# A recurrent layer in one ratio: mixes folded into split weights, value products on VectorE, two normalizations on ScalarE, and a new order

## The chip, the cores and the metric

The kernel runs on one core of one Trainium2 chip. The time is the device time of one execution in microseconds, from runs that compute all outputs. Lower is better.

## The reference, cut to what matters

The program is a small language model for 8 sequences of 1024 tokens with 128 channels: a lookup of embeddings, a recurrent layer, a fixed nibble layer, attention and a mixture of experts. The change touches the first part only:

```python
h = take(weight, tokens)
x = layernorm(h)                       # x1
h1 = layernorm(x) * ln1_g + ln1_b;  hh = h1 shifted by one token
xk = h1 * mix_k + hh * (1 - mix_k)     # xv, xr likewise
k, v, r = xk @ Wk.T, xv @ Wv.T, xr @ Wr.T
# per token t, with carried aa, bb, pp:
ww = first + k;  p = max(pp, ww);  e1 = exp(pp - p);  e2 = exp(ww - p)
y = (e1 * aa + e2 * v) / (e1 * bb + e2)
p2 = max(pp + w, k);  e1b = exp(pp + w - p2);  e2b = exp(k - p2)
aa, bb, pp = e1b * aa + e2b * v,  e1b * bb + e2b,  p2
x = x + (sigmoid(r) * y) @ Wo.T                           # x2
h2 = layernorm(x) * ln2_g + ln2_b;  fk, fr = mixes of h2 with h2 shifted
x = x + sigmoid(fr @ Fr.T) * (relu(fk @ Fk.T) ** 2 @ Fv.T)
h = h + x;  h = h + layernorm(h)                          # nibble layer adds nothing else here
X = layernorm(h)                                          # input of attention
```

## The kernel before, in words

The work of the five engines is written out by hand, one instruction queue for each engine, with semaphores between them. `stage_rwkv` is the first of five stages, and the next one starts when all engines have left it. The later stages (attention, routing, experts, combination) are the same text before and after.

A batch is one sequence: 1024 tokens, held either as eight tiles of 128 tokens by 128 channels or, turned, as channels by 1024 tokens. Three batches are in work at once. `step(f, b, e)` does the *front* of batch f (gather, x1, k, v, r, the scans, y, x2), the *back* of batch b = f - 1 (the squared-ReLU part, `hB`, `fk`, `hidden`, `rk`) and the *end* of batch e = f - 2 (the nibble normalization and the input `X_tok` of attention). There are ten steps: two at the start, a loop, and two at the end without a front. Each engine runs its own `step`, in the order in which it is written.

On VectorE (DVE) `ln_stats` computes mean and variance of eight tiles (8 `bn_stats`, 8 `bn_aggr`, one addition), GpSimd (POOL) raises the variance to the power -0.5 in `rstd`, and `ln_apply` subtracts and multiplies, again on DVE in eight instructions of 128x128. `front_mix` and `back_mix` form the mixes with the shifted tokens (`dif`, `xk`, `xv`, `xr`, `fk`, `fr`). TensorE (PE) turns tiles with `turn` (eight 128x128 transposes) and multiplies with `wide` (two matmuls of 128x512; all data is float32, and the profile has two records for each of these matmuls, so one `wide` is x4). ScalarE (ACT) copies k and v out of PSUM (`ks`, `vs`), takes the four exponentials of `front_args`, the sigmoids and `squared_relu`, which reads one of the four hidden blocks from PSUM, so that `hidden_block` 2 and 3 wait for blocks 0 and 1 to be read. POOL also gathers the embeddings of the next batch by eight indirect DMAs and makes the two value products:

```python
pool.tensor_tensor(value_in, e2b[:, :], vs[:, :], ALU.mult)
pool.tensor_tensor(value_now, e2[:, :], vs[:, :], ALU.mult)
```

`wide(B0, w_fv, hidden)` gives the last products of the back (`kv_done`); `back_gate` waits for them. In `step` of PE they stand ahead of the multiplication of y by `w_o` (`wo_done`), for which `front_out` waits. SyncE sets 32 buffers in DRAM to their first values once x1 of the second batch is there.

## Time and profile before

| | |
|---|---|
| median of 3 runs | 3614.41 us (3611.62 to 3616.30) |
| the profiled execution | 3618.43 us, span 3616.7 us |
| `stage_rwkv` | from 0 to 635.3 us of the span (end of the last `X_tok`) |
| busy in the whole span | PE 2689.3, DVE 2480.4, ACT 1590.7, POOL 1303.7 us |

PE is TensorE, DVE VectorE, ACT ScalarE, POOL GpSimd. The span is the time between the first and the last instruction of the profiled execution. A time of a stage is read from the starts of instructions in it. The tiles of the first stage begin with `s_` in the profile; `ACC` there is the scratch buffer that holds `x2`, `emb_kept`, `emb_x2` and `hidden`.

### The profile page before, as it was taken

The page shows a single profiled execution, that of the slowest core. Times are in us where ns is not written, and L with a number is a line of the kernel's source. Part 1 is how long each engine was busy: PE and PEld are TensorE (multiplying, and loading weights), DVE is VectorE, ACT ScalarE, POOL GpSimd, SP SyncE. Part 2 cuts the span into 40 slices and gives each one's busy share as a digit, 9 for nine tenths or more (in the row PEclk, how much of TensorE's full clock was granted, in tenths as well). Part 3 has the DMA queues.
Part 4 walks back from the last instruction along what each step waited for, and adds up shares of the span by engine and source line. Part 5 has one row for each costly group of instructions (what it writes and reads, how often), then busy time and mean ns, then how long its engine had stood idle before and what let it go on. Part 6 is the DMA issues. An engine that isn't in the chain of part 4 may idle for free. (4 is left out here: it accounts for less than half of the span.)

```text
span 3616.7 us, 54648 instructions
## 1 busy us (share of the span) xinstructions
PE 2689.3 (74%) x15709; PEld 1186.3 (33%) x15709; DVE 2480.4 (69%) x4649; ACT 1590.7 (44%) x2723; POOL 1303.7 (36%) x1924
## 2 busy tenths in 40 slices
PE   1554454599999999998968999999998996554352
PEld 1222222133333333333312334334333332433231
DVE  6888996677777777776628777777777772688124
ACT  1332232055555555555633555555555555332110
POOL 4443432333423332333212333433333321265563
PEclk7677677599999999999977999999999998676675
DMA  0600000100101101001000110100101100000336
GB/s 22 198 6 6 6 6 0 59 27 28 45 27 37 36 19 49 32 28 45 10 26 30 45 37 28 45 33 31 45 22 42 35 20 5 14 18 9 88 97 161
DMA packets 138036, 137.21 MB, mean 38 GB/s; under 512 B 39612, under 2 KB 104154, under 8 KB 137729
## 3 DMA queue, kind: packets, MB, share of 16 engines
q1 hardware_dynamic: 127488, 122.28, 10.6%
q0 software_dynamic: 10240, 11.25, 1.1%
q8 instruction: 142, 2.33, 0.3%
q14 instruction: 166, 1.35, 0.1%
HBM read 79.44 MB, written 63.05 MB: 39 GB/s over the span
## 5 line engine op out<-in xcount | busy, mean ns | idle before, releaser
L1224 ACT ACTIVATE s_pt<-s_scoreT 128x512 f32<-128x512 f32 x2048 | 1111.1, 596 | 862.9 <-PE s_scoreT L1335 715.3
L985 DVE TENSOR_REDUCE s_mg<-s_score 128x32 f32<-128x1024 f32 x1024 | 1241.8, 1223 | 357.2 <-PE s_score L1297 334.0
L1342 PE MATMUL s_psV<-s_pt,s_v_aug 128*64 128x512 f32 x4096 | 1074.2, 601 | 1.3 <-ACT s_oT L1208 0.9
L1297 PE MATMUL s_score<-s_ka,s_qa 96*64 96x512 bf16 x4096 | 652.8, 398 | 109.4 <-DVE s_mg L985 71.1
L1335 PE MATMUL s_scoreT<-s_qa,s_ka 99*64 99x512 bf16 x4096 | 651.0, 388 | 47.7 <-ACT s_pt L1224 38.6
L888 POOL TENSOR_TENSOR s_mg<-s_mg,s_mx 128x512 f32<-128x512 f32 x64 | 67.0, 1047 | 1172.0 <-DVE s_mx L992 1172.0
L1335 PEld LDWEIGHTS s_scoreT<-s_qa,s_ka 99*64 99x64 bf16 x4096 | 227.1, 110 | 627.1 <-ACT s_pt L1224 455.7
L1342 PEld LDWEIGHTS s_psV<-s_pt,s_v_aug 128*64 128x64 f32 x4096 | 293.2, 138 | 187.9 <-ACT s_oT L1208 17.9
L1297 PEld LDWEIGHTS s_score<-s_ka,s_qa 96*64 96x64 bf16 x4096 | 235.3, 112 | 353.4 <-DVE s_mg L985 135.0
L1593 POOL DMA_INDIRECT slot_x<-s_rows,s_slot_b x128 | 129.1, 1008 | 116.9 <-DVE s_slot_b L1711 77.6
L1906 POOL DMA_INDIRECT pair_y<-s_ye,s_xe x128 | 125.1, 977 | 73.3 <-issue 37.8
L434 ACT ACTIVATE s_hB<-s_psB,s_vecs 128x1024 f32<-128x1024 f32 x8 | 9.6, 1206 | 314.4 <-PE s_psB L473 314.4
L881 POOL TENSOR_TENSOR s_mg<-s_mg 128x256 f32<-128x256 f32 (+4 forms) x320 | 125.6, 393 | 56.6 <-issue 20.2
L1278 PE MATMUL s_misc<-s_w_tm,s_xT 128*64 128x384 f32 x512 | 115.3, 532 | 31.5 <-DVE s_qkv L1020 30.0
L200 POOL TENSOR_TENSOR s_rs<-s_veps,s_exponent 128x8 f32<-128x8 f32 x24 | 41.0, 1706 | 242.6 <-DVE s_veps L276 242.6
L881 POOL TENSOR_TENSOR s_sq<-s_sq 128x256 f32<-128x256 f32 (+3 forms) x256 | 109.3, 427 | 36.9 <-issue 0.9
L473 PE MATMUL s_psB<-ident,s_fk 128*128 128x128 f32 x64 | 15.7, 428 | 143.7 <-DVE s_fk L280 143.7
L1961 DVE TENSOR_TENSOR s_gT<-s_sg,s_psH 128x256 f32<-128x256 f32 x32 | 13.5, 422 | 157.2 <-ACT s_sg L1951 157.2
L1020 DVE TENSOR_TENSOR s_qkv<-s_misc,s_b_tm 128x384 f32<-128x384 f32 x128 | 71.1, 556 | 64.9 <-PE s_misc L1278 64.6
L984 DVE TENSOR_REDUCE s_all_low<-s_score 128x1 f32<-128x32 f32 x64 | 12.3, 192 | 147.6 <-PE s_score L1297 147.6
L853 POOL TENSOR_TENSOR s_parts<-s_qk,s_parts 128x1024 bf16<-128x1024 f32 x32 | 68.2, 2130 | 109.5 <-ACT s_parts L1204 109.5
L478 PE MATMUL s_psB<-s_fk,s_w_fk 128*128 128x512 f32 x128 | 74.7, 726 | 41.6 <-DVE s_fk L288 41.4
(264 smaller groups left out, 3485.5 us busy)
## 6 DMA issues: line engine op xcount, KB each, us to landing
parts_dram<-s_parts SPq DMA_DIRECT2D x32, 768.0 KB, 3.3
s_ka<-parts_dram SPq DMA_DIRECT2D x128, 96.0 KB
s_qa<-parts_dram SPq DMA_DIRECT2D x128, 96.0 KB
slot_x<-s_empty SPq DMA_DIRECT2D x16, 516.0 KB, 7.0
s_xe<-slot_x SPq DMA_DIRECT2D x32, 258.0 KB, 2.8
pair_y<-s_empty SPq DMA_DIRECT2D x16, 512.0 KB, 6.9
s_ka<-parts_dram SPq DMA_DIRECT2D x128, 64.0 KB
s_qa<-parts_dram SPq DMA_DIRECT2D x128, 64.0 KB
```

The source lines that it names most:

```text
L478: last = pe.matmul(dst[:, bass.ts(h, HALF)], w, src[:, bass.ts(h, HALF)], start=start, stop=stop)
L853: pool.tensor_tensor(parts[:, 1, :], qk32[:, :], parts[:, 0, :], ALU.subtract)
L881: pool.tensor_tensor(tile[:, :, 0:width], tile[:, :, 0:width], tile[:, :, width:2 * width], ALU.add)
L985: dve.tensor_reduce(mg[s % 2][:, i, :], score[:, i % 2, :, :].rearrange("p b n -> p (b n)").rearrange("p (g n) -> p g n", g=GROUPS), AX.X, ...
L1020: dve.tensor_tensor(qkv[:, j, :], misc[:, 0:3 * D], b_tm[:, :], ALU.add).then_inc(misc_free, 1)
L1224: act.activation(pt[:, h, i % 2, :], scoreT[:, h, :], ACT.Exp, scale=SCALE).then_inc(exp_done, 1)
L1278: last = pe.matmul(misc[c * TILE:(c + 1) * TILE, 0:3 * D], xT[:, bass.ts(2 * j + c, TILE)], w_tm[:, :], start=True, stop=True)
L1297: last = pe.matmul(score[c * TILE:(c + 1) * TILE, i % 2, half, :], qa[r][0:KROWS, h, bass.ts(2 * t + c, TILE)], ka[r][0:KROWS, h, bass.ts( ...
L1335: last = pe.matmul(scoreT[c * TILE:(c + 1) * TILE, h, :], ka[p][:, h, bass.ts(2 * t + c, TILE)], qa[p][:, h, bass.ts(th, HALF)], start=Tru ...
L1342: last = pe.matmul(psV[h * VW:(h + 1) * VW, :], v_aug[p][:, t, h, :], pt[:, h, i % 2, :], start=(t == 0), stop=(t == TPB - 1))
L1593: pool.indirect_dma_start(out=slot_x, out_offset=bass.IndirectOffsetOnAxis(ap=slot_b[:, k, j:j + 1], axis=0), in_=rows[k][:, j, :], in_off ...
L1906: pool.indirect_dma_start(out=pair_y, out_offset=bass.IndirectOffsetOnAxis(ap=xe[r][:, u, D:ROW].bitcast(I32), axis=0), in_=ye[r][:, u, :] ...
```

## The change

**One ratio.** Numerator and denominator of y are divided by e1: y = (aa + q v) / (bb + q) with q = exp(first + k - pp), whose argument is clamped at 60. So `front_args` has one clamp, ACT takes three exponentials for a batch, and DVE has one addition where it had a multiplication and an addition. The two value products are made on DVE.

**Split weights.** The mixes for k, v, r and fr are no longer formed. Each of the four weights is split once, at the start, into `w_now` (weight times mix) and `w_prev` (the rest), and `shifted` multiplies the tokens by the one and the shifted tokens by the other into the same PSUM bank: four matmuls of 128x512 where there were two. `fk` is still mixed on DVE.

**Normalizations.** `x1` and `X_tok` are computed on ACT (`normalize`, eight activations of 128x128 with scale and bias from memory), for which POOL also makes `nb` = -mean times rstd. The nibble layer is h * (1 + rstd) + nb in eight instructions in place.

**Order.** DVE takes the statistics of the next embeddings late in a step (`emb_stats(f + 1)`, behind `back_gate`), begins with `front_norm`, and forms the arguments of the exponentials ahead of `back_mix`. ACT takes the exponentials ahead of all four blocks of `squared_relu`; PE has the front's projections ahead of the hidden blocks.

The diff, cut to its core (the POOL arithmetic of `rstd_emb` is the one that stood in `step` with a product for `nb` behind it; the first part is POOL and the statistics of DVE):

```diff
+                def step(f, b, e, emb_next=True):
                     if e is not None:
                         rstd(LN_ATT, e + 1)
+                        pool.tensor_tensor(nb[LN_ATT][:, :], nmean[LN_ATT][:, :], rs[LN_ATT][:, :],
+                                           ALU.mult).then_inc(rstd_ready[LN_ATT], 1)
                     if f is not None:
 
                         wait_apart(pool, x1_ready, f + 1, preset)
+                        pool.drain()
                         pool.tensor_copy(emb_kept, emb[:, :, :])
                         pool.drain()
-                        if gather_next:
+                        if emb_next:
+                            pool.wait_ge(nrm_ready, f + 1)
                             gather(f + 1)
-
-                        pool.wait_ge(exp_ready, 4 * f + 2)
-                        pool.tensor_tensor(value_in, e2b[:, :], vs[:, :], ALU.mult).then_inc(values_ready, 1)
-                        pool.wait_ge(exp_ready, 4 * f + 4)
-                        pool.tensor_tensor(value_now, e2[:, :], vs[:, :], ALU.mult).then_inc(values_ready, 1)
+                            rstd_emb(f + 1)
                         rstd(LN_X2, f + 1)
+                        pool.sem_inc(rstd_ready[LN_X2], 1)
                     if b is not None:
                         rstd(LN_NIB, b + 1)
+                        pool.tensor_tensor(nb[LN_NIB][:, :], nmean[LN_NIB][:, :], rs[LN_NIB][:, :], ALU.mult)
+                        pool.tensor_scalar(rs[LN_NIB][:, :], rs[LN_NIB][:, :], 1.0, None,
+                                           ALU.add).then_inc(rstd_ready[LN_NIB], 1)
                     if f is not None:
 
                         pool.tensor_tensor(emb_x2, emb_kept, x2, ALU.add).then_inc(sum_ready, 1)
...
+                for k, (w, mix) in enumerate(MIXED):
+                    dve.tensor_scalar(w_now[:, k, :], w[:, :], vec(mix), None, ALU.mult)
+                dve.drain()
+                for k, (w, mix) in enumerate(MIXED):
+                    last = dve.tensor_tensor(w_prev[:, k, :], w[:, :], w_now[:, k, :], ALU.subtract)
+                last.then_inc(w_ready, 1)
...
                         dve.bn_aggr(mv[n][:, j, :], stats[n][:, j, :])
                     dve.drain()
+                    dve.tensor_scalar(nmean[n][:, :], mv[n][:, :, 0], -1.0, None, ALU.mult)
                     dve.tensor_scalar(veps[n][:, :], mv[n][:, :, 1], LN_EPS, None, ALU.add).then_inc(var_ready[n], 1)
...
+                def emb_stats(f):
+                    dve.wait_ge(gathered, (f + 1) * (16 * TPB))
+                    ln_stats(LN_EMB, of(emb))
```

The rest of DVE, ACT and PE, without most of the lines that go (they stand in the functions above):

```diff
                     dve.drain()
-                    dve.tensor_scalar(e1[:, :], dif[:, :], 0.0, None, ALU.max).then_inc(arg_ready, 1)
-                    dve.tensor_scalar(e2[:, :], dif[:, :], 0.0, None, ALU.min).then_inc(arg_ready, 1)
+                    dve.tensor_scalar(ratio[:, :], ratio[:, :], RATIO_MAX, None, ALU.min).then_inc(arg_ready, 1)
 
                 def front_wkv(f):
 
...
+                    dve.wait_ge(exp_ready, 3 * f + 3)
+                    dve.tensor_tensor(den[:, :], bb[:, 0:SEQ], ratio[:, :], ALU.add)
+                    dve.drain()
+                    dve.reciprocal(den[:, :], den[:, :])
+                    dve.wait_ge(kv_copied, 2 * f + 2)
+                    dve.tensor_tensor(value_in[:, :], e2b[:, :], vs[:, :], ALU.mult)
+                    dve.tensor_tensor(num[:, :], ratio[:, :], vs[:, :], ALU.mult)
+                    dve.drain()
+                    dve.tensor_tensor_scan(aa[:, 1:SEQ + 1], e1b[:, :], value_in[:, :], 0.0, ALU.mult, ALU.add)
                     dve.wait_ge(gate_ready, f + 1)
-                    dve.tensor_tensor(xk[:, :], xk[:, :], gate[:, :], ALU.mult)
-                    dve.drain()
-                    dve.tensor_tensor(y[:, :], xv[:, :], xk[:, :], ALU.mult).then_inc(y_ready, 1)
+                    dve.tensor_tensor(den[:, :], den[:, :], gate[:, :], ALU.mult)
+                    dve.drain()
+                    dve.tensor_tensor(num[:, :], num[:, :], aa[:, 0:SEQ], ALU.add)
+                    dve.drain()
+                    dve.tensor_tensor(y[:, :], num[:, :], den[:, :], ALU.mult).then_inc(y_ready, 1)
...
                     dve.wait_ge(hB_ready, b + 1)
                     dve.tensor_tensor(difB[:, :], hB[:, 1:SEQ + 1], hB[:, 0:SEQ], ALU.subtract)
                     dve.drain()
-                    mixed(fk, difB, hB, FMIXK, mixB_ready)
-                    mixed(fr, difB, hB, FMIXR, mixB_ready)
+                    dve.scalar_tensor_tensor(out=fk[:, :], in0=difB[:, :], scalar=vec(FMIXK), in1=hB[:, 0:SEQ],
+                                             op0=ALU.mult, op1=ALU.add).then_inc(mixB_ready, 1)
...
                     dve.wait_ge(rstd_ready[LN_NIB], b + 1)
-                    ln_apply(LN_NIB, of(nrmB), lambda j: H_tok[:, b * TPB + j, :], rs[LN_NIB])
-                    dve.drain()
-                    dve.tensor_tensor(h, h, nrmB, ALU.add)
+                    for j in range(TPB):
+                        h = H_tok[:, b * TPB + j, :]
+                        dve.tensor_scalar(h, h, rs[LN_NIB][:, j:j + 1], nb[LN_NIB][:, j:j + 1], ALU.mult, ALU.add)
                     dve.drain()
...
+                def step(f, b, e, emb_next=True):
+                    if f is not None:
+                        front_norm(f)
                     if e is not None:
                         end_attention(e)
                     if b is not None:
                         back_norm(b)
                     if f is not None:
-                        front_norm(f)
-                    if e is not None:
-                        end_out(e)
+                        front_args(f)
                     if b is not None:
                         back_mix(b)
                     if f is not None:
-                        front_mix(f)
-                        front_args(f)
                         front_wkv(f)
                     if b is not None:
                         back_gate(b)
                     if f is not None:
+                        if emb_next:
+                            emb_stats(f + 1)
                         front_out(f)
                     if b is not None:
                         back_nibble(b)
 
...
+                def normalize(n, dst, src):
+                    for j in range(TPB):
+                        last = act.activation(dst(j), src(j), ACT.Identity, bias=nb[n][:, j:j + 1], scale=rs[n][:, j:j + 1])
+                    return last
...
                 def step(f, b, e):
+                    if f is not None:
+                        act.wait_ge(rstd_ready[LN_EMB], f + 1)
+                        if b is not None:
+                            act.wait_ge(var_ready[LN_X2], f)
+                        normalize(LN_EMB, lambda j: x1[:, j, :], lambda j: emb[:, j, :]).then_inc(x1_ready, 1)
+                        act.wait_ge(nrm_T, f + 1)
+                        act.activation(hT[:, 1:SEQ + 1], F0[:, :], ACT.Identity, bias=vec(LN1B),
+                                       scale=vec(LN1G)).then_inc(h_ready, 1)
+                        act.wait_ge(proj, 3 * f + 1)
+                        act.activation(ks[:, :], F1[:, :], ACT.Copy).then_inc(kv_copied, 1)
+                    if e is not None:
+                        act.wait_ge(rstd_ready[LN_ATT], e + 1)
+                        normalize(LN_ATT, lambda j: X_tok[:, e * TPB + j, :], lambda j: H_tok[:, e * TPB + j, :])
                     if b is not None:
                         act.wait_ge(nrmB_T, b + 1)
                         act.activation(hB[:, 1:SEQ + 1], B0[:, :], ACT.Identity, bias=vec(LN2B),
                                        scale=vec(LN2G)).then_inc(hB_ready, 1)
...
+                        for k, buf in enumerate((e1b, e2b, ratio)):
+                            act.wait_ge(arg_ready, 3 * f + k + 1)
+                            act.activation(buf[:, :], buf[:, :], ACT.Exp).then_inc(exp_ready, 1)
                         act.wait_ge(proj, 3 * f + 2)
                         act.activation(vs[:, :], F0[:, :], ACT.Copy).then_inc(kv_copied, 1)
                     if b is not None:
-                        squared_relu(1, b)
+                        squared_relu(0, b)
                     if f is not None:
                         act.wait_ge(proj, 3 * f + 3)
                         act.activation(gate[:, :], F1[:, :], ACT.Sigmoid).then_inc(gate_ready, 1)
...
                     if b is not None:
+                        squared_relu(1, b)
                         squared_relu(2, b)
                         squared_relu(3, b)
                         act.wait_ge(fr_done, b + 1)
...
+                def shifted(dst, k, h):
+                    wide(dst, w_now[:, k, :], h[:, 1:SEQ + 1], stop=False)
+                    return wide(dst, w_prev[:, k, :], h[:, 0:SEQ], start=False)
+
                 def step(f, b, e):
+                    if f is not None:
+                        pe.wait_ge(nrm_ready, f + 1)
+                        turn(F0, nrm).then_inc(nrm_T, 1)
+                        pe.wait_ge(h_ready, f + 1)
+                        shifted(F1, TO_K, hT).then_inc(proj, 1)
                     if b is not None:
                         pe.wait_ge(nrmB_ready, b + 1)
                         turn(B0, nrmB).then_inc(nrmB_T, 1)
                     if f is not None:
-                        pe.wait_ge(nrm_ready, f + 1)
-                        turn(F0, nrm).then_inc(nrm_T, 1)
+                        shifted(F0, TO_V, hT).then_inc(proj, 1)
+
+                        pe.wait_ge(kv_copied, 2 * f + 1)
+                        shifted(F1, TO_R, hT).then_inc(proj, 1)
                     if b is not None:
...
+                        pe.wait_ge(mixB_ready, b + 1)
+                        for j in range(HID // P):
+                            hidden_block(j, b)
                         pe.wait_ge(relu_out, 4 * b + 3)
-                        wide(B1, w_fr[:, :], fr).then_inc(fr_done, 1)
+                        shifted(B1, TO_FR, hB).then_inc(fr_done, 1)
```

In the order of **DVE** in the loop, between the normalization of the back and the scan of `bb`, before (`s_dif` and `s_x...` are the mixes, `s_e` the two clamped arguments):

```order
L358 TENSOR_TENSOR s_rk<-s_hB 128x1024
L288 SCALAR_TENSOR_TENSOR s_fk<-s_rk,s_vecs,s_hB 128x1024
L288 SCALAR_TENSOR_TENSOR s_fr<-s_rk,s_vecs,s_hB 128x1024
L300 TENSOR_TENSOR s_dif<-s_hT 128x1024
L288 SCALAR_TENSOR_TENSOR s_xk<-s_dif,s_vecs,s_hT 128x1024
L288 SCALAR_TENSOR_TENSOR s_xv<-s_dif,s_vecs,s_hT 128x1024
L288 SCALAR_TENSOR_TENSOR s_xr<-s_dif,s_vecs,s_hT 128x1024
L308 ISA
L309 SCALAR_TENSOR_TENSOR s_pp<-s_decay,s_ks 128x1024
L312 SCALAR_TENSOR_TENSOR s_e1b<-s_pp,s_decay 128x1024
L314 TENSOR_TENSOR s_e2b<-s_ks,s_pp 128x1024
L316 SCALAR_TENSOR_TENSOR s_dif<-s_ks,s_vecs,s_pp 128x1024
```

and now, where `s_ratio` is the argument of the one exponential:

```order
L297 TENSOR_SCALAR s_fk<-ACC,s_mv,s_rs 128x128 x8
L314 ISA
L315 SCALAR_TENSOR_TENSOR s_pp<-s_decay,s_ks 128x1024
L318 SCALAR_TENSOR_TENSOR s_e1b<-s_pp,s_decay 128x1024
L320 TENSOR_TENSOR s_e2b<-s_ks,s_pp 128x1024
L322 SCALAR_TENSOR_TENSOR s_ratio<-s_ks,s_vecs,s_pp 128x1024
L325 TENSOR_SCALAR s_ratio<-s_ratio 128x1024
L362 TENSOR_TENSOR s_rk<-s_hB 128x1024
L364 SCALAR_TENSOR_TENSOR s_fk<-s_rk,s_vecs,s_hB 128x1024
```

The difference and the three mixes of the front and one mix of the back are gone, and the arguments now stand ahead of what is left of the back's mixing.

On **PE** in the loop, the front's projections and the hidden blocks before (`F0`, `F1`, `B0`, `B1` are the four PSUM buffers):

```order
L478 MATMUL s1_psB1<-s1_fk,s1_w_fk 128x512 x2
L498 ISA
L478 MATMUL s1_psF1<-s1_xk,s1_w_k 128x512 x2
L500 REGISTER_ALU
L478 MATMUL s1_psF0<-s1_xv,s1_w_v 128x512 x2
L478 MATMUL s1_psB0<-s1_fk,s1_w_fk 128x512 x2
L505 REGISTER_ALU
L507 ISA
L478 MATMUL s1_psF1<-s1_xr,s1_w_r 128x512 x2
L484 ISA
L478 MATMUL s1_psB1<-s1_fk,s1_w_fk 128x512 x2
```

and now:

```order
L490 MATMUL s1_psF1<-s1_hT,s1_w_now 128x512 x2
L490 MATMUL s1_psF1<-s1_hT,s1_w_prev 128x512 x2
L510 REGISTER_ALU
L485 MATMUL s1_psB0<-ident,s1_fk 128x128 x8
L490 MATMUL s1_psF0<-s1_hT,s1_w_now 128x512 x2
L490 MATMUL s1_psF0<-s1_hT,s1_w_prev 128x512 x2
L515 ISA
L490 MATMUL s1_psF1<-s1_hT,s1_w_now 128x512 x2
L490 MATMUL s1_psF1<-s1_hT,s1_w_prev 128x512 x2
L490 MATMUL s1_psB1<-s1_fk,s1_w_fk 128x512 x2
L490 MATMUL s1_psB0<-s1_fk,s1_w_fk 128x512 x2
L496 ISA
```

Each projection of the front is now two rows, and all of them stand ahead of the first hidden block; the turn of the back's tokens stands behind the projection to k.

## Rows read from the trace of the kernel before

**Rows 1.** Windows, one step: us; busy PE, PEld, DVE, ACT, POOL; granted clock; DMA share, GB/s.

```profile
254.40:326.40 72.00, 34.44 (x90) 18.05 (x89) 64.67 (x135) 20.93 (x21) 29.17 (x22) 0.72 0.03 7
```

**Rows 2.** Tile s_xk: minimum/median/maximum ns, first and last start.

```profile
L328 DVE TENSOR_TENSOR s_xk<-s_e,s_bb x8: 3092/3105/3171, 51.8 to 547.9; 128x1024 f32<-128x1024 f32 x8
L330 DVE TENSOR_TENSOR s_xk<-s_xk,s_e x8: 1226/3216/3217, 55.1 to 551.1; 128x1024 f32<-128x1024 f32 x8
L332 DVE RECIPROCAL s_xk<-s_xk x8: 6552/6552/6554, 56.4 to 554.4; 128x1024 f32<-128x1024 f32 x8
...
L343 DVE TENSOR_TENSOR s_e<-s_xv,s_xk x8: 1226/1226/1227, 68.9 to 566.9; 128x1024 f32<-128x1024 f32 x8
```

**Rows 3.** Timeline of DVE, steady step: start us, us, engine, line, operation.

```profile
284.81 1.22 DVE L348 TENSOR_TENSOR ACC<-s_x,s_psF 128x1024 f32<-128x1024 f32 x1 [2.72 <-PE s_psF L522]
...
288.77 1.22 DVE L374 TENSOR_TENSOR H_tok<-ACC,s_psB 128x1024 f32 x1
...
304.75 2.13 DVE L280 TENSOR_SCALAR s_xk<-s_emb,s_mv,s_rs_ln 128x128 f32<-128x128 f32 x8
...
321.54 2.29 DVE L309 TENSOR_TENSOR_SCAN s_pp<-s_decay,s_ks 128x1024 f32<-128x1024 f32 x1 [0.99 <-ACT s_ks L444]
...
328.21 0.68 DVE L320 TENSOR_SCALAR s_e<-s_dif 128x1024 f32<-128x1024 f32 x1
330.33 2.29 DVE L325 TENSOR_TENSOR_SCAN s_bb<-s_e1b,s_e2b 128x1024 f32<-128x1024 f32 x1 [1.43 <-ACT s_e2b L455]
```

**Rows 4.** Timeline of POOL, steady step.

```profile
296.80 1.84 POOL L207 TENSOR_TENSOR s_rs<-s_veps,s_exponent 128x8 f32<-128x8 f32 x1
...
303.06 1.73 POOL L200 TENSOR_TENSOR s_rs<-s_veps,s_exponent 128x8 f32<-128x8 f32 x1
```

**Rows 5.** Line groups to 420 us: POOL gathers.

```profile
L193 POOL DMA_INDIRECT s_emb<-in_emb,s_ids_b x56 | 63.0, 1124 | 20.6 <-issue 20.6
```

**Rows 6.** Timeline of PE, steady step.

```profile
262.26 3.78 PE L478 MATMUL s_psB<-s_fr,s_w_fr 128*128 128x512 f32 x4 [5.24 <-ACT ACC L429]
...
281.02 3.76 PE L522 MATMUL s_psF<-s_w_o,s_e 128*128 128x128 f32 x16 [7.29 <-DVE s_e L343]
...
325.44 3.60 PE L478 MATMUL s_psB<-s_fk,s_w_fk 128*128 128x512 f32 x8
```

**Rows 7.** Timeline of ACT, steady step.

```profile
327.00 1.28 ACT L455 ACT_TABLE_LOAD   x1
328.29 1.06 ACT L455 ACTIVATE s_e1b<-s_e1b 128x1024 f32<-128x1024 f32 x1
...
332.10 1.00 ACT L427 ACTIVATE ACC<-s_psB 128x1024 f32<-128x1024 f32 x1
...
334.13 1.01 ACT L427 ACTIVATE ACC<-s_psB 128x1024 f32<-128x1024 f32 x1
```

**Rows 8.** Line groups of ACT, whole span, shapes apart.

```profile
L438 ACT ACTIVATE s_hT<-s_psF,s_vecs 128x1024 f32<-128x1024 f32 x8 | 9.6, 1205 | 30.2 <-PE s_psF L473 30.2
...
L446 ACT ACTIVATE s_vs<-s_psF 128x1024 f32<-128x1024 f32 x8 | 8.2, 1023 | 5.8 <-PE s_psF L478 5.8
...
L1745 ACT ACTIVATE s_std<-s_std 128x8 f32<-128x8 f32 x8 | 1.7, 208 | 41.2 <-DVE s_std L1621 41.2
```

**Rows 9.** Tile s_hB: the mixing before fk.

```profile
L288 DVE SCALAR_TENSOR_TENSOR s_fk<-s_rk,s_vecs,s_hB x8: 1283/1284/1887, 93.3 to 596.1; 128x1024 f32<-128x1024 f32 x8
```

**Rows 10.** Timeline of DVE, last steps.

```profile
581.36 4.14 DVE L280 TENSOR_SCALAR s_fk<-H_tok,s_mv,s_rs 128x128 f32<-128x128 f32 x8 [1.75 <-POOL s_rs L200]
...
617.13 1.22 DVE L367 TENSOR_TENSOR s_rk<-s_gateB,s_psB 128x1024 f32<-128x1024 f32 x1 [18.52 <-PE s_psB L478]
```

**Rows 11.** Timeline of POOL, last steps.

```profile
581.29 2.34 POOL L237 TENSOR_TENSOR ACC<-ACC 128x1024 f32<-128x1024 f32 x1
```

**Rows 12.** Timeline of PE, a later stage.

```profile
3102.10 2.05 PE L1792 MATMUL s_psT<-s_w_s,s_gT 128*128 128x128 f32 x16 [1.93 <-DVE s_gT L1639]
...
3129.52 3.78 PE L1792 MATMUL s_psT<-s_w_s,s_gT 128*128 128x128 f32 x16 [1.80 <-DVE s_gT L1639]
```

144 lines of the change are left out of this document (51 added, 93 removed).

## The prediction, made before the changed kernel ran

> **What bounds the kernel now.** I read the windows view of one step first, then DVE's timeline over the same 72 us, then the other engines there, then the tiles whose price varies.
>
> One steady step takes 72.0 us, and DVE is busy for 64.7 of them, PE for 34, ACT for 21, POOL for 29 [rows 1]. The reader is to see that the rest is a few short waits of DVE: 1.0 for k, 1.4 for an exponential, 2.7 for the product of y with `w_o` [rows 3]. So DVE's instruction list is the step. It is also slowed: the same sum of 128x1024 costs 1.23 us in the first step and 3.22 in the others, and its neighbour 3.1 in all [rows 2]. These are the two instructions that run while POOL makes the value products. The gated products run from 68.9 to 566.9 us for eight batches [rows 2], 71.1 apart. Outside stand 68.9 us before the first y and 68.4 behind the last (stage end 635.3, the table above).
>
> **What goes and comes on DVE.** Gone in a step: four mixing instructions of the front and one of the back, `x1`, `X_tok`, one 128x1024 addition of the nibble layer, one clamp, one multiplication of 128x1024. Two value products come. Prices: a two-input instruction of 128x1024 is 1.23 alone [rows 2], 1.3 with the drain behind it; eight normalizations 2.05 (2.13 with the last one's end) [rows 3]; a mix 1.28 [rows 9]. The small `nmean` costs 0.1. What is left is 49 us, less than 54: DVE will no longer be busy all the time, and the step is set by a loop of waits through PE. I lay out that loop.
>
> **Stretch A, on DVE, from the last product of the back (`kv_done`) to `fk` written.** Gate product 1.2. Statistics of the next embeddings 2.75. x2 with its statistics 4.05 (in the trace 3.96 from the start of L348 to the start of L374 [rows 3], and `nmean`). The nibble sum with its statistics 4.05. `front_norm` 2.05. Then `end_attention` waits for POOL: behind the power, 1.8, POOL now has a drain and two small instructions. The chain with two powers and four small ones took 6.26 [rows 4], so a small one costs (6.26 - 1.84 - 1.73) / 4 = 0.7; the new wait chain is 1.8 + 2 x 0.7 = 3.2, of which `front_norm` hides 2.05: wait 1.1. `end_attention` itself: its eight instructions start together with POOL's 2.34 sum, as they did at 581.3 us, and took 4.14 there instead of 2.13 [rows 10, 11]; I take 4.14, and 2.75 for statistics. `back_norm` 2.05. The arguments 6.67 (five instructions: from 321.54 to the second clamp at 328.21 [rows 3]). `back_mix` 2.5. POOL's copy of the embeddings now falls into the arguments; a copy fell on a mix once and made it 1.89 instead of 1.28 [rows 9]: 0.6. Sum: 1.2 + 2.75 + 4.05 + 4.05 + 2.05 + 1.1 + 4.14 + 2.75 + 2.05 + 6.67 + 2.5 + 0.6 = 33.9.
>
> **Stretch B, on PE and ACT, from `fk` to `kv_done`.** Two `wide` at the full clock (2.4 GHz) are 3.60 with the last one's end, 0.2 of it, so one is 1.7; at half clock (1.2 GHz) one is 3.78 with the end, so 3.6 [rows 6]. Block 0: 1.7. A squared ReLU is 2.03 [rows 7], read 2.1 with the hand-over. ACT then loads the sigmoid's table, 1.29 (327.00 to 328.29 [rows 7]), makes `gate`, 1.0, and only then squares block 1, 2.1; so block 3 can start 1.7 + 2.1 + 1.3 + 1.0 + 2.1 = 8.2, with hand-overs 8.4, after `fk` and ends at 10.1. `fr` is doubled, 3.4, and waits for block 2 to be read, 10.4. Then Fv, four `wide`, 6.9. Sum 20.8 with the hand-overs.
>
> Beside B, DVE makes y: the scan of bb 2.4 (2.29 and a drain [rows 3]), the sum 1.3, reciprocal 6.5 [rows 2], two value products 2.45, the scan of aa 2.3, three products and sums 3.8: 18.7, so it ends 2 us before `kv_done` and costs nothing. If the sum behind bb stays at 3.1 because its operands and not POOL made it slow, y still ends at 20.5. That is the place where the contention removed from DVE is worth nothing by itself. `w_o` then runs on PE, 16 pieces of 128 columns in 2.05 at full clock [rows 12], under the gate product and the statistics (3.95).
>
> **Step: 33.9 + 20.8 = 54.7 us.**
>
> Covers. *k on ACT:* a turn is half of what `w_o` is at half clock (3.76 [rows 6]), 1.9; `hT` 1.2; k at half clock for four pieces of eight, 5.3; copy 1.0 [rows 8]; with hand-overs about 9.8 after `front_norm`; DVE has 1.1 + 4.14 + 2.75 + 2.05 = 10.0. If the clock rises later it shows up as a wait of up to 1.8. *ACT:* an activation of 128x1024 with scale and bias in memory takes 1.205, one without 1.023, one of 128x8 0.208 [rows 8]. A line between the last two gives 0.31 at 128 columns, with the 0.18 of the two operands 0.49; neighbours overlap a little, so I take 0.4, eight 3.2. Bounds are 0.2 (the smallest) and 1.2 (the largest) each, so 1.6 to 9.6. `x1` lies beside `front_norm` and the turn (slack 0.8 at 3.2). `X_tok` stands ahead of `hB` with 1.4 slack. At 0.6 each both would begin to cost, about 0.5 in a step. *The gather:* 12 us on POOL (63.0 + 20.6 over 56, eight times [rows 5]); it starts after the copy and is needed some 32 us later.
>
> **Head and tail.** To the first y, 68.9 now: two mixing instructions leave the path (2.5), a second `wide` at half clock joins it (3.6); a clamp goes (0.6), the multiplication and the slowed sum, 3.1 + 1.2 in this step, become one of 1.3 (-3.0); behind the reciprocal one instruction more (+1.3); POOL no longer runs beside the scan (some -1.5). About 66. Splitting the weights, eight instructions of 128x128, is done before the first embeddings are there. From the first y to the second: y 1.2, `w_o` at half clock 3.8, x2 4.05, `front_norm` 2.05 behind POOL's chain of 6.26 + 0.7 that began with the statistics (wait 1.9), turn, `hT`, k at half clock and its copy 11.5, arguments 6.7, mix 2.5, and the way to y 17.5: 51. Six steps of 54.7: 328.2. The tail: 68.4 now; Fv in front of `w_o` +2.1, `fr` doubled +2.2, POOL's longer chains +3.5, last `X_tok` on ACT +1.3, less two additions 2.5 and one `X_tok` 2.05: about 73.5. The empty wait of 18.5 there [rows 10] stays. Sum 66 + 51 + 328.2 + 73.5 = 518.7 against 635.3: -116.6. From the profiled execution, 3618.4 - 116.6 = 3501.8; that execution is 4.0 above the median of the runs (3614.4), so the median should be 3497.8, say 3498. Nothing in the later stages moves.
>
> **Where a page and the rows part.** From table load to the next activation the rows show 1.29 [rows 7]. The Trainium skill, "ScalarE: Activation LUTs", section "What ACT_TABLE_LOAD costs", adds a drain of about 1.38 to the 1.28 of each switch. By that rule the sum would be: stretch B 1.4 longer, the step 56.1, the run about 3508, an estimate by that page. The row decides, and the table switches stay two for a step; chance 0.02.
>
> **Rivals.**
>
> *The PE clock falls in the gaps* (0.18). B has gaps of 2 us and more in front of block 3, and 2.2 lie between k and the back's turn. A gap of 1.93 was followed by 16 pieces in 2.05, full clock; one of 1.80, with little work ahead of it, by the same in 3.78, half clock [rows 12]. So both happen. Losing one wide or two in B makes the step 57.3, with k late too 60: run 3514 to 3534. It would take the cover from k too. The Trainium skill says in "TensorE: Matmul & The Clock Gate", section "HAM oscillation", that gaps in PE's work send the clock down again; the trace agrees at one of these two gaps.
>
> *Slower than before* (0.02): the clock stays at 1.2 GHz through the whole step, since PE's work is now cut by waits. Every `wide` at 3.57: A grows by the wait for k, 1.8, B becomes 14.3 + 7.1 + 14.3 = 35.7, behind v and r at 7.1 each, which now end after `fk` (about 5): the step 77. The stage ends near 690 (six steps of 77, a tail of 110), the run near 3670. It decides from a step of about 74 on: 116.6 / 6 above 54.7. Against it: before, the clock rose in every step once PE had been at work for some microseconds.
>
> *Shifted operand* (0.05). No row shows a matmul that reads `hT` from its second column. Bounds: no price, or double (the next known price of a piece is that of half clock). Double makes the step 61.4, the run 3545; half as much more, 56.7 and about 3514. DVE's scans write from the same second column and take 2.29 like one another [rows 3], which speaks for no price; I take none.
>
> *The gather becomes the wait* (0.02). It has nearly 20 us of slack; the zeroing of buffers runs beside it once. Price then: some 10 us, once.
>
> *Faster than the sum* (0.11): POOL's sum and copy fall elsewhere (-2.6 in a step) and small POOL instructions cost 0.3: step near 52, run 3475 to 3485.
>
> *The forecast*, a step of 54 to 56.5, has 0.60: 3487 to 3514.
>
> **Numbers.** 3498; range 3476 to 3534, which leaves out the shifted operand at full price, the slow clock and a little at each end. A difference of 0.2%, 7 us, is what these runs can tell. Faster 0.96, same 0.01, slower 0.03.
>
> **What would show it.** The step should be 54 to 56.5 between two y; DVE should wait about 2 for `kv_done` and 1 for the nibble's rstd and nowhere else for over 1 us; the sum behind bb should take 1.23; eight `x1` about 3.2; block 3 should start 8.4 after `fk`. Wrong would be: a wait for k of over 2, half clock in B, or y ending after `kv_done`.

## The result, and the profile after

| | before | after |
|---|---|---|
| median of the runs | 3615.36 us (4 runs, 3611.62 to 3633.07) | 3502.33 us (4 runs, 3496.88 to 3509.74) |
| ratio, 95% interval | | 0.9693 [0.9669, 0.9716] |
| profiled execution: time, span | 3618.43, 3616.7 us | 3496.88, 3495.1 us |
| end of the last `X_tok` | 635.3 us | 526.85 us (523.66 + 3.19) |
| step, mean of the last six | 72.1 us | 56.5 us |

The change made the kernel 113 us faster; forecast were 117. One step, y to y, in the windows view (columns as in [rows 1]):

```profile
226.85:283.40 56.55, 38.05 (x104) 18.31 (x103) 48.82 (x116) 26.16 (x35) 25.84 (x24) 0.82 0.03 9
283.40:339.64 56.24, 38.09 (x106) 18.26 (x105) 49.18 (x116) 26.15 (x35) 26.18 (x24) 0.85 0.03 9
```

DVE is busy for 49 of 56.4 us, as worked out, and no longer all the time. Its timeline over one step (start us, us, engine, line, operation, and in brackets the idle time ahead of it with its releaser) answers to [rows 3]:

```profile
283.40 1.23 DVE L346 TENSOR_TENSOR s_y<-s_num,s_den 128x1024 f32<-128x1024 f32 x1
288.88 1.22 DVE L371 TENSOR_TENSOR s_rk<-s_gateB,s_psB 128x1024 f32<-128x1024 f32 x1 [4.26 <-PE s_psB L490]
...
292.60 1.21 DVE L352 TENSOR_TENSOR ACC<-s_x,s_psF 128x1024 f32<-128x1024 f32 x1
...
303.21 3.96 DVE L386 TENSOR_SCALAR H_tok<-H_tok,s_rs,s_nb  x8 [0.20 <-POOL s_rs L242]
...
309.83 2.14 DVE L297 TENSOR_SCALAR s_fk<-ACC,s_mv,s_rs 128x128 f32<-128x128 f32 x8
312.79 2.64 DVE L315 TENSOR_TENSOR_SCAN s_pp<-s_decay,s_ks 128x1024 f32<-128x1024 f32 x1 [0.82 <-ACT s_ks L448]
...
321.09 1.28 DVE L364 SCALAR_TENSOR_TENSOR s_fk<-s_rk,s_vecs,s_hB 128x1024 f32<-128x1024 f32 x1
322.29 2.29 DVE L330 TENSOR_TENSOR_SCAN s_bb<-s_e1b,s_e2b 128x1024 f32<-128x1024 f32 x1
324.73 1.23 DVE L333 TENSOR_TENSOR s_den<-s_bb,s_ratio 128x1024 f32<-128x1024 f32 x1
```

The reader is to see two waits: 4.26 for the last product of the back and 0.82 for k. The sum behind bb takes 1.23. The wait for the nibble's rstd is 0.20. PE, columns alike (the first two rows are from the step before, the others from the same step), answers to [rows 6]:

```profile
270.42 1.98 PE L490 MATMUL s_psB<-s_fk,s_w_fk 128*128 128x512 f32 x4 [0.52 <-ACT ACC L431]
274.79 3.05 PE L490 MATMUL s_psB<-s_fk,s_w_fk 128*128 128x512 f32 x4 [2.39 <-ACT ACC L431]
...
303.06 1.97 PE L485 MATMUL s_psF<-ident,s_den 128*128 128x128 f32 x8 [11.63 <-DVE s_den L297]
306.33 3.64 PE L490 MATMUL s_psF<-s_hT,s_w_now 128*128 128x512 f32 x4 [1.30 <-ACT s_hT L445]
...
322.43 7.13 PE L490 MATMUL s_psB<-s_fk,s_w_fk 128*128 128x512 f32 x12 [2.44 <-DVE s_fk L364]
331.95 1.98 PE L490 MATMUL s_psB<-s_fk,s_w_fk 128*128 128x512 f32 x4 [2.39 <-ACT ACC L431]
...
337.53 7.03 PE L490 MATMUL s_psB<-ACC,s_w_fv 128*128 128x512 f32 x16
```

Here the reader is to see how `wide` (x4) takes 1.7 at one place (7.03 for four of them, with the last one's end) and 3.0 to 3.6 at another, and gaps of 11.63, 2.44 and 2.39 ahead of such places. ACT in the same step and at its last `X_tok`, and POOL:

```profile
298.64 3.18 ACT L435 ACTIVATE s_x<-s_emb,s_nb,s_rs 128x128 f32<-128x128 f32 x8 [15.68 <-POOL s_nb L215]
...
312.65 3.17 ACT L435 ACTIVATE X_tok<-H_tok,s_nb,s_rs  x8
...
326.47 1.06 ACT L431 ACTIVATE ACC<-ACC 128x1024 f32<-128x1024 f32 x1
327.54 1.28 ACT L466 ACT_TABLE_LOAD   x1
328.83 1.02 ACT L466 ACTIVATE s_gate<-s_psF 128x1024 f32<-128x1024 f32 x1
329.75 1.02 ACT L429 ACTIVATE ACC<-s_psB 128x1024 f32<-128x1024 f32 x1
```

```profile
523.66 3.19 ACT L435 ACTIVATE X_tok<-H_tok,s_nb,s_rs 128x128 f32<-128x128 f32 x8 [21.69 <-POOL s_nb L225]
```

```profile
302.42 0.25 POOL L241 TENSOR_TENSOR s_nb<-s_nmean,s_rs 128x8 f32<-128x8 f32 x1
302.74 0.31 POOL L242 TENSOR_SCALAR s_rs<-s_rs 128x8 f32<-128x8 f32 x1
302.94 2.35 POOL L246 TENSOR_TENSOR ACC<-ACC 128x1024 f32<-128x1024 f32 x1
...
312.24 1.03 POOL L231 COPY ACC<-s_emb 128x1024 f32<-128x1024 f32 x1
```

**Where the 121.6 us between the two spans lie.** The stage gave 108.5 (635.3 to 526.8). The rest is not of the change: the first reduction of the attention's scores stands 108.5 earlier too, but the last one 121.3 earlier. The tile's rows, first of before, then of after (minimum/median/maximum ns, first and last start):

```profile
L985 DVE TENSOR_REDUCE s_mg<-s_score x1024: 1209/1225/1227, 682.8 to 2995.5; 128x32 f32<-128x1024 f32 x171
```

```profile
L993 DVE TENSOR_REDUCE s_mg<-s_score x1024: 1209/1224/1226, 574.3 to 2874.2; 128x32 f32<-128x1024 f32 x171
```

This stretch of unchanged code lasted 2312.7 and 2299.9 us here, and 2293.5 to 2316.2 over the twelve profiles below, 23 us apart. So one execution's total doesn't tell 10 us in the stage; the step and the start of that first reduction do. The table gives both.

A second place in unchanged code moves with the build. From the last write of `s_active` to the `IOTA` of a later stage it is 10.0 to 10.8 us in twelve of the fourteen profiles (2939.2 to 2949.6 in the changed kernel), but 22.6 in the run with values on POOL and 29.4 in the one with norms on DVE:

```profile
L1191 DVE TENSOR_TENSOR s_active<-s_gate x2: 160/160/161, 1745.9 to 2948.3; 128x1 int32<-128x1 f32 x2
L1574 POOL IOTA s_iota_i<- x1: 187/187/187, 2970.9 to 2970.9; 128x64 int32 x1
```

The pages of these two profiles have 178 and 179 packets on the instruction queue q14, the others 165 or 166. Their medians are longer by 11 and 16 us than the stage accounts for, so this is probably there in each execution of these two kernels. What causes it isn't shown.

### The profile page after: what moved, and what is told of

Same layout as the page of the kernel before. It is cut to its first block and busy times, and to the rows that moved or that the text cites. A ratio compares the mean times of both kernels' runs of the same rounds, so it can differ in the third digit from the quotient of the medians.

```text
span 3495.1 us, 54825 instructions
## 1 busy us (share of the span) xinstructions
PE 2715.0 (78%) x15830; PEld 1191.2 (34%) x15837; DVE 2356.8 (67%) x4505; ACT 1630.7 (47%) x2841; POOL 1255.4 (36%) x1940
## 5 line engine op out<-in xcount | busy, mean ns | idle before, releaser
L992 DVE TENSOR_REDUCE s_all_low<-s_score 128x1 f32<-128x32 f32 x64 | 12.2, 191 | 140.8 <-PE s_score L1305 140.8
L1928 PE MATMUL s_psX<-ident,s_xe 128*128 128x128 f32 x128 | 27.0, 349 | 102.1 <-DMA s_w<-in_w 102.0
L1207 ACT ACTIVATE s_qk<-s_misc,s_b_qk 128x512 f32<-128x512 f32 x64 | 44.0, 687 | 113.1 <-PE s_misc L1294 92.1
L485 PE MATMUL s_psF<-ident,s_den 128*128 128x128 f32 x64 | 15.7, 427 | 102.3 <-DVE s_den L297 102.3
```

## The experiments

Each is the changed kernel with the edit shown; "before, values" starts from the kernel before. Step: mean over the last six y to y. First reduction: its start in the profile. Ratio: to the kernel before on the same chip.

| edit | step | first reduction | median us | ratio, 95% |
|---|---|---|---|---|
| the kernel before | 72.1 | 682.8 | | |
| the changed kernel | 56.5 | 574.3 | 3502.3 | 0.9693 [0.9669, 0.9716] |
| gate later on ACT | 53.7 | 557.2 | 3480.9 | 0.9617 [0.9587, 0.9646] |
| gaps filled | 55.1 | 564.9 | 3498.2 | 0.9682 [0.9651, 0.9713] |
| statistics first | 54.5 | 562.1 | 3497.0 | 0.9671 [0.9645, 0.9697] |
| values on POOL | 56.4 | 575.0 | 3513.9 | 0.9714 [0.9687, 0.9741] |
| sum late | 60.6 | 599.8 | 3523.0 | 0.9762 [0.9736, 0.9788] |
| gaps filled, k warm | 54.8 | 562.1 | 3496.7 | 0.9669 [0.9642, 0.9695] |
| combined, sum late | 52.6 | 546.8 | 3472.1 | 0.9625 [0.9594, 0.9655] |
| before, values on DVE | 70.8 | 673.2 | 3605.2 | 0.9966 [0.9953, 0.9980] |
| combined, sum on POOL | 51.6 | 542.6 | 3467.7 | 0.9595 [0.9563, 0.9628] |
| combined, sum on DVE | 50.7 | 532.7 | 3461.3 | 0.9581 [0.9549, 0.9614] |
| norms on DVE | 61.2 | 601.8 | 3545.9 | 0.9817 [0.9786, 0.9848] |
| mixes on DVE | 61.6 | 607.7 | 3529.9 | 0.9781 [0.9748, 0.9814] |

**Gate later on ACT.**

```diff
-squared_relu(0, b); gate sigmoid; squared_relu(1..3, b)
+squared_relu(0..3, b); gate sigmoid
```

> The sigmoid of the front's gate (with its table load) stands on ScalarE behind the four squared ReLUs instead of behind the first. Theory: in the changed kernel the table load and the sigmoid, 2.3 us, stand in the chain from fk to the last product of the back (block 3 cannot start before the square of block 1), and the gap that they make also brings the half clock. Then the stretch from fk written to the last product falls from 22.5 to 19.5 or 20.5 us, DVE's wait for that product from 3.7 to 5.5 down to 1 to 2.5, the step from 56.5 to 53.5 to 54.5, and the run is 12 to 20 us shorter. Rival 1: the stretch is set by the clock alone and the gap merely moves: 56 or more for a step, under 4 us for the run. Rival 2: the gate comes too late for y: DVE waits for ScalarE in front of the product with the gate, and the step stays above 55.5.

The stretch from fk to the last product went from 23.0 to 20.4 on average over six steps, the step to 53.7, the first reduction 17.1 us earlier. In the ACT timeline the squares now follow each other and the table load comes last; on PE block 3 (start 266.50) waits 0.52 and not 2.39. ACT's rows, then PE's:

```profile
269.61 1.06 ACT L431 ACTIVATE ACC<-ACC 128x1024 f32<-128x1024 f32 x1
270.69 1.28 ACT L467 ACT_TABLE_LOAD   x1
271.98 1.02 ACT L467 ACTIVATE s_gate<-s_psF 128x1024 f32<-128x1024 f32 x1
```

```profile
258.87 7.11 PE L488 MATMUL s_psB<-s_fk,s_w_fk 128*128 128x512 f32 x12 [2.44 <-DVE s_fk L364]
266.50 1.98 PE L488 MATMUL s_psB<-s_fk,s_w_fk 128*128 128x512 f32 x4 [0.52 <-ACT ACC L431]
```

By the medians the run is 21 us shorter, a little more than was expected. The theory holds: the switch and the sigmoid stood in PE's chain. Neither rival does. What is left of the half clock is behind the gap of 2.44 ahead of block 0 (12 pieces in 7.11). In two steps of seven all of it runs at full clock, and the stretch is 19.3; against the 21.45 of the next run, whose clock is full too, the switch and the sigmoid by themselves are worth 2.2, and the rest of the 2.8 in the step is clock.

**Gaps filled.**

```diff
+if f is not None: wide(B1, w_fk[:, 0:P], hT[:, 0:SEQ])   # ahead of the wait for fk
 for j in range(4): hidden_block(j, b)
+    if j == 2: wide(F0, w_fk[:, 0:P], hT[:, 0:SEQ])
```

> Two products of 128x1024 whose results nothing reads are added in each step, one in front of the wait for fk, one behind the third hidden block, where PE has gaps of 2.4 us. The outputs stay the reference's. Theory: these gaps send the clock to half, and that costs 1.2 to 2 us of each step. Then the blocks 0 to 3 each take 1.7 to 1.8 us instead of up to 2.8, DVE's wait for the last product falls by 1 to 2 us, the step goes to 54.8 to 55.5 and the run is 6 to 10 us shorter. Rival: the half clock has another cause, or the time between the blocks is hand-over: the step stays at 56.5 or grows by what the added products push, up to 1.0, and the run is the same or up to 6 us longer.

PE's timeline in one step:

```profile
370.20 1.88 PE L490 MATMUL s_psB<-s_hT,s_w_fk 128*128 128x512 f32 x4
373.06 3.70 PE L490 MATMUL s_psB<-s_fk,s_w_fk 128*128 128x512 f32 x8 [0.98 <-DVE s_fk L364]
377.28 1.98 PE L490 MATMUL s_psB<-s_fk,s_w_fk 128*128 128x512 f32 x4 [0.52 <-ACT ACC L431]
379.10 1.88 PE L490 MATMUL s_psF<-s_hT,s_w_fk 128*128 128x512 f32 x4
381.66 1.98 PE L490 MATMUL s_psB<-s_fk,s_w_fk 128*128 128x512 f32 x4 [0.68 <-ACT ACC L431]
```

Every `wide` from 370 us to the last product takes 1.7, and the stretch from fk to the last product is 21.45 in each of the six steps, where it was 22.2 to 24.1. So the half clock behind the gaps cost 1.6 of the 23.0. The step fell by 1.3 and the first reduction came 9.4 earlier; of the run's time the intervals overlap, so that alone shows nothing (by the medians 4 us, where 6 to 10 were expected).

**Statistics first.** `emb_stats(f + 1)` stands ahead of `back_gate(b)`.

> The statistics of the next embeddings (2.75 us on DVE) stand in front of the gate product instead of behind it. Theory: DVE waits 3.7 to 5.5 us for the last product of the back, so they fit into that wait; w_o (2.05 on PE behind the last product) is then covered by the gate product alone (1.2), so 0.9 comes back. The step falls from 56.5 to 54.6 to 55.0, the run by 9 to 12 us, and the wait for the last product shows 1.0 to 2.7. Rival: the rows of the gather are not there yet, DVE waits for them in front of the statistics and the step stays at 56.5. Second rival: POOL's chain behind the statistics ends earlier and is worth nothing, but w_o at half clock (3.8) takes all of it back: step 56.4.

Step 54.5, first reduction 12.2 earlier: as the theory says, though the run's median fell by 5.4 only, where 9 to 12 were expected. DVE's wait for the last product is 1.66 in most steps, and 0.56 is left for `w_o`. PE's clock behaved alike in all steps here (22.8 for the stretch).

**Values on POOL.** The two products on POOL, behind its gathers.

> The two value products go back from VectorE to GpSimd; all else is the changed kernel. Theory of the prediction: the sum behind bb is slowed again from 1.23 to about 3.1 and the products take 2.3 to 2.5 each on POOL, but DVE has 2.45 less to do there and the end of y is covered by PE's stretch; the step stays within 0.5 of 56.5 and the run within 4 us. Rival: the collision of the two engines was a large part of the gain, its return makes y later than the last product: a step of 58 or more, a run at least 9 us longer.

Step and first reduction are the same (56.4, +0.7 us), as the theory says. The run's median is not: it rose by 11.5 us, where the theory allowed 4 and the rival asked for 9. The time isn't in this stage; in the profile, the way from `s_active` to the `IOTA` shown above is 12.2 longer. One part of the theory missed: the sum behind bb stayed at 1.23 in all batches but the first two and the last (2.88, 3.15 and 3.16, with the products beside it; the last has no gathers). First DVE's rows, then POOL's:

```profile
326.80 1.23 DVE L339 TENSOR_TENSOR s_den<-s_bb,s_ratio 128x1024 f32<-128x1024 f32 x1
328.10 6.55 DVE L341 RECIPROCAL s_den<-s_den 128x1024 f32<-128x1024 f32 x1
```

```profile
330.12 2.36 POOL L239 TENSOR_TENSOR s_value_in<-s_e2b,s_vs 128x1024 f32<-128x1024 f32 x1
332.44 2.36 POOL L240 TENSOR_TENSOR s_num<-s_ratio,s_vs 128x1024 f32<-128x1024 f32 x1
```

The gathers held the products back until the reciprocal ran, and beside it neither engine was slowed (6.55 and 2.36). So what this run shows is that the place of the products is worth nothing in the changed kernel, and not what a collision in each step would cost there.

**Before, values on DVE.** The kernel before with this one part of the change.

> The kernel before with one part of the change alone: the two value products on VectorE, behind the reciprocal, nothing on GpSimd in their place. Theory: the product of 3.1 and the sum of 3.2 were slow because GpSimd worked beside them; both fall to 1.23, which gives 3.9 back, the two products cost 2.6: the step goes from 72.0 to 70.7 and the run is 8 to 11 us shorter than before. Rival: they are slow by their operands: the step is 74.6 and the run 18 us longer.

The rows of the tile s_xk (ns as in [rows 2]):

```profile
L324 DVE TENSOR_TENSOR s_xk<-s_e,s_bb x8: 1224/1226/1227, 50.1 to 538.6; 128x1024 f32<-128x1024 f32 x8
L326 DVE TENSOR_TENSOR s_xk<-s_xk,s_e x8: 1224/1225/1226, 51.4 to 539.9; 128x1024 f32<-128x1024 f32 x8
```

Both instructions of [rows 2] fell from 3.1 and 3.2 to 1.23 with the same operands: POOL beside them had made them slow. The step fell by 1.3, the run to 0.9966 [0.9953, 0.9980], 12 us. This part alone, then, gives about a tenth of the change.

**Sum late.** POOL's sum for `emb_x2` waits for k of the next batch.

```diff
+pool.wait_ge(kv_copied, 2 * f + 1); pool.tensor_tensor(emb_x2, emb_kept, x2, ALU.add)  # ahead of the copy
-pool.tensor_tensor(emb_x2, emb_kept, x2, ALU.add)   # at the end of the step
```

In addition, DVE's x2 of the next batch waits for the sum.

> GpSimd's sum of x2 and the kept embeddings is made one step later, after k is copied, so that it no longer runs beside the eight normalizations of end_attention. Theory of a loop with two bounds: end_attention falls from 4.1 to 2.1, but k is ready at the same time as before, so DVE's wait for k grows by 2 (from 0.5 to 2.1 to 2.5 to 4), and the sum now slows the scan of pp and one argument by 0.5 to 2: the step stays at 56.5 to 58, the run is the same or up to 10 us longer. Rival: DVE's own list is the bound of this stretch: the step falls by 2 to 54.5 and the run by 12.

DVE's timeline, then POOL's:

```profile
319.20 2.14 DVE L390 TENSOR_SCALAR H_tok<-H_tok,s_rs,s_nb  x8 [0.20 <-POOL s_rs L247]
...
330.05 2.29 DVE L317 TENSOR_TENSOR_SCAN s_pp<-s_decay,s_ks 128x1024 f32<-128x1024 f32 x1 [3.92 <-ACT s_ks L452]
332.42 3.15 DVE L320 SCALAR_TENSOR_TENSOR s_e1b<-s_pp,s_decay 128x1024 f32<-128x1024 f32 x1
335.49 2.05 DVE L322 TENSOR_TENSOR s_e2b<-s_ks,s_pp 128x1024 f32<-128x1024 f32 x1
```

```profile
330.10 4.39 POOL L230 TENSOR_TENSOR ACC<-ACC 128x1024 f32<-128x1024 f32 x1 [3.83 <-ACT s_ks L452]
334.85 1.62 POOL L236 COPY ACC<-s_emb 128x1024 f32<-128x1024 f32 x1 [0.36 <-issue]
```

`end_attention` fell to 2.14, and the wait for k rose to 2.2 to 3.9: the loop with two bounds is right. But the step rose by 4.1 and not by up to 1.5. The sum began 0.05 behind the scan of pp and took 4.39, the scan kept its 2.29; then the next argument took 3.15 instead of 1.28 and, beside the copy, the one behind it 2.05 instead of 1.22. With the half clock behind a gap of 5.35 the stretch to the last product grew to between 23.3 and 24.4, 24.0 on average.

**Gaps filled, k warm.** Six more unread products of 128x1024 ahead of the turn.

> The two added products whose results nothing reads, as in the run that fills PE's gaps, and six more of them ahead of the turn of the normalized embeddings, where PE stands idle for 11.6 us in each steady step. The outputs stay the reference's. Theory: PE then comes to the turn and to k at full clock: k's four pieces of each half take 3.5 instead of 6.8, k is copied 3 to 4 us earlier, DVE's wait for k (0.6 to 2.1) is gone and the step falls from 54.9 to 53.8 to 54.3; the run is 3 to 7 us shorter than with the two alone, 12 to 16 shorter than the changed kernel. Rival: the added work ends too late (it takes 10.4 at full clock and 21 at half) and pushes the turn: the step is 57 or more. Second rival: the clock doesn't hold, k takes 6.8 as before, the step stays at 54.9.

The wait for k went to nothing, but the step fell by 0.3 only (54.8). Two things gave the rest back. The scan now starts first and the copy second, which puts the collision on the argument: 2.29 and 1.83 where it was 2.64 and 1.28. And in two of the six steps PE came late: the first half of v took 3.5 behind gaps of 3.11 and 2.87, so that the unread product ahead of `fk` was still running and block 0 began 1.3 behind `fk` (151.99 against 150.71); the stretch to the last product was 22.6 there and 21.45 in the other four. k's first half still took 3.54 in some steps, behind the gap of 1.34 and 1.30 around the turn, but nothing waited for k. The first reduction (12.2 earlier) and the ratio agree with a small gain over filled gaps and don't prove it.

**Combined.** Gate later, statistics first, one product ahead of the wait for fk, six ahead of the turn; with the sum late, at its old place on POOL, or made by DVE at the end of its step.

> Together: gate sigmoid behind the squared ReLUs, statistics of the next embeddings in front of the gate product, GpSimd's sum one step later, one added product ahead of the wait for fk and six ahead of the turn. Theory: PE's stretch (19.3 or less) is shorter than DVE's (18.6 + 2.75), k is early, so DVE's list is the bound: its busy time of 49 less 2 for the sum's collision, plus hand-overs and up to 1.5 for the sum beside the scan: a step of 49 to 51, the run 3455 to 3470. Rival: k is the second bound and takes the 2 us of the sum back: 51.5 to 53, the run 3470 to 3485.

> The combined kernel, but with GpSimd's sum at its old place beside the eight normalizations. Theory: the late sum cost more than it gave, since it slowed two argument instructions (3.15 and 2.05 instead of 1.28 and 1.22) and gave 2.0 back in end_attention; here end_attention takes 4.0 again, the arguments 7.0, and the wait for k of 0.9 is gone: a step of 51.0 to 51.5 instead of 52.6, the run 6 to 10 us shorter than the combined kernel, 3462 to 3468. Rival: DVE's list is the same length at either place: 52.4 to 52.8 and no difference.

> As the run before it, but VectorE makes the sum of x2 and the kept embeddings itself, at the end of its step, and GpSimd only copies. Theory: 1.3 more of instructions on DVE, 1.9 to 2.0 less of collision, so 0.6 to 0.7 less in a step: 50.3 to 50.9, the run 3458 to 3464. Rival: the sum delays the start of front_norm and so k, whose wait was nearly covered: the step is 51.3 or more.

In the last, DVE's sum also waits until POOL has copied the embeddings. Steps of 52.6, 51.6 and 50.7. The first went to its rival: k was waited for (0.65 to 0.95), and two arguments took 3.15 and 2.05. The second lies 0.1 above the expected range, the third in it; in time alone their intervals overlap. The last in the windows view, one step:

```profile
214.15:264.88 50.73, 45.73 (x134) 21.34 (x133) 48.75 (x117) 26.20 (x35) 23.95 (x23) 1.00 0.04 10
```

The granted clock is 1.00 in the whole step, and DVE waits 0.39 in it: its list of 48.8 and the hand-overs are the bound again. This version beats both kernels: 0.9581 of before, and its interval [0.9549, 0.9614] lies below that of the changed kernel [0.9669, 0.9716].

**Norms on DVE, mixes on DVE.** One part of the change undone each: `x1` and `X_tok` by `ln_apply` on DVE; for the other a difference and three mixes on DVE ahead of unsplit weights (`w_k`, `w_v`, `w_r`).

> The changed kernel with one part undone: the normalizations that make x1 and X_tok go back to VectorE. Theory: 4.2 us more on DVE in the stretch from the last product to fk, against which only DVE's wait for k (0.5 to 2.1) can be set: a step of 58.8 to 60.2 instead of 56.5, the run 14 to 24 us longer than the changed kernel. Rival: k comes later too, since end_attention stands behind x1, and nothing is absorbed: 60.7 and 27 us.

> The changed kernel with one part undone: k, v and r get their row mixes as four instructions on VectorE ahead of unsplit weights. Theory: DVE has 5.2 us more (a difference 1.3 and three mixes 1.28 each) in the same stretch; k now waits for two of them behind end_attention but is one product of 128x1024 instead of two, so its wait grows by 1 to 3: a step of 62.5 to 65, the run 36 to 50 us longer. Rival: PE, with half of the products, is at full clock or out of the way earlier, so that the wait for k vanishes and 3 to 4 us of the 5.2 come back: a step of 58 to 60, the run 10 to 20 us longer.

Norms: 61.2, first reduction 27.5 later. By the medians the run is 44 us longer; what the stage doesn't account for is again in the way from `s_active` to the `IOTA`, 19.0 longer here. In the stage this is the rival's time but not its reason: k was no longer waited for, so 1.1 was absorbed; `X_tok` ran beside POOL's copy and took 2.93 instead of 2.1, and the gap ahead of the hidden blocks grew to 4.68, with half clock behind it (stretch to the last product 23.9). Mixes: 61.6, 33.4 later, between the two expectations: 5.2 more on DVE, 1.1 less for k, 0.6 more in the stretch to the last product. Undone one at a time, the two parts are thus worth 4.7 and 5.1 us of a step that became 15.6 shorter; such values need not add up. The ratio alone and the order alone were not tried.

## Why the prediction was right, and which step of it missed

The total was: 3498 against 3502.33, in the range and in the likeliest case. In the stage 518.7 was forecast and 526.8 measured, so the gain was put 8 us too high. That the medians lie only 4 us from the forecast is in part luck: the scatter of the later stages hid some of the miss.

| term | predicted | measured |
|---|---|---|
| to the first y | 66 | 63.5 |
| first to second y | 51 | 50.5 |
| six steps | 328.2 (54.7 each) | 338.8 (56.5 each) |
| tail | 73.5 | 74.1 |

The head was 2.5 shorter than forecast, mostly in two places: k's second half took 2.39 and not 3.6, and the scan of bb fell from 4.49 to 2.28, 2.2 where 1.5 was taken. The terms of the tail add up to 73.0, not 73.5.

- **DVE's list**: 49 forecast, 48.8 and 49.2 measured. Right, and so was its consequence, that the loop through PE becomes the bound.
- **Stretch A**, 33.9: measured 33.7 on average (33.3 to 34.3), but made up otherwise. Without the wait for k it is 32.5. POOL's small instructions follow each other after 0.32 (302.42 to 302.74) and not after 0.7, so the wait for the nibble's rstd was 0.2 and not 1.1. The chain that the 0.7 was read from [rows 4] holds an idle time of 0.81 behind its first power; its small instructions stand 0.37 apart (300.27 to 300.64). `end_attention` with 4.0 to 4.2 (forecast 4.14) and the copy on the scan (+0.35, forecast 0.6) were right.
- **Stretch B, the step that failed**: 20.8 forecast, 23.0 measured (22.2 to 24.1; A and B together are 56.7: they are counted from one gate product to the next, and the steps of the table from y to y). The term "block 3 can start 8.2, with hand-overs 8.4, after fk" measured 8.7 and 9.7, and the `wide` behind the gaps took up to 3.0. All `wide` of B were priced at full clock, and the half clock behind gaps was made a rival. The run with filled gaps prices that: 21.45 without it, so 1.6 from the clock, and 0.6 is left for hand-overs counted too low. DVE waited 4.4 for the last product and not 2. Half clock in B was among the signs of being wrong that the prediction named.
- **The rival "the clock falls in the gaps"** (0.18) is thus what happened in part: the mechanism was there in every step in some measure (the lowest stretch B was 22.2, 21.45 without it), and the step of 56.5 lay at the edge of the forecast's range (56.5) and under the rival's 57.3. A gap of 2.39 was followed once by a `wide` of 3.05 and once by one of 1.98, a gap of 2.65 by full clock, so the length of a gap doesn't settle it here. Half of the rival's price, 1.3, put into the sum would have come near the 1.6; that is said in hindsight.
- **Cover for k**: 9.8 against 10.0, with a wait of up to 1.8. Measured 0.5 to 2.1, mean 1.15. k came 9.5 to 11.0 behind the end of `front_norm` (303.00 to 312.79 in the step shown), but DVE had only 9.0 to lay over it, since the wait for the rstd was 0.2 and not 1.1. So what A gained at that wait it paid for k. The size was forecast, but as a chance and not as a term; one wait of six passed the 2 named as a sign of error.
- **y ends before the last product**: 18.6 (266.1 to 284.6), forecast 18.7. Right; the run with values on POOL confirms that work taken off DVE there is worth nothing.
- **ACT**: eight normalizations 3.18 (3.2). **Shifted operand**: no price; pieces that read `hT` from the second column take 1.73 for `wide`, the others 1.71 (312.95 to 314.68, to 316.39). **Gather**: never waited for. **Contention**: the sum behind bb 1.23.
- **Table load**: 327.54 to 328.83, 1.29, right behind the square that ends at 327.53. The Trainium skill's extra drain ("ScalarE: Activation LUTs", "What ACT_TABLE_LOAD costs") isn't in these rows, though the step came out near the 56.1 that it would have given; the filled gaps show another cause.
- **Later stages**: "nothing moves" holds for the code, but their scatter of 23 us was not in the forecast's working. The way from `s_active` to the `IOTA` was 10.4 before and after.

## What to carry over

When work is taken off the engine that bounds a loop, lay out the next loop with its waits and price PE in it as it runs between gaps, at both clocks, before giving a sum. Then look in that loop for what is there by order only: here a table switch and a sigmoid ahead of a square cost 2.8 us a step. Judge such edits by the step in the trace where the total scatters by more than they bring, or moves with the build in code that the edit doesn't touch.
